# A vision-transformer layer on one core: weight casts moved into the transfers, four pieces of work put elsewhere

**Profiler page.** The page is one execution under the profiler, slowest core; times in us unless marked ns, Lnnn a source line. Parts: engine busy times, 40 slices in busy tenths (PEclk is TensorE's granted clock), DMA queues, the critical chain, the costliest instruction groups (busy, mean ns, idle before and its releaser), DMA issues.

```text
span 134.4 us, 5241 instructions
## 1 busy us (share of the span) xinstructions
PE 122.1 (91%) x2203; PEld 109.5 (82%) x2203; DVE 98.3 (73%) x245; ACT 88.7 (66%) x221; POOL 78.2 (58%) x86
## 2 busy tenths in 40 slices
PE   6998799999999999999989798999699999999910
PEld 2495699998978999998978687988699999999910
DVE  1497846795999968779998989783845696575582
ACT  0976974699898959599995766778342743727200
POOL 0004692609928769069683282959895746557622
PEclk9999999999999999999999999999999999999997
DMA  4999994000000000000000000000000001102022
GB/s 136 283 375 422 423 419 160 0 5 2 5 7 0 5 5 5 0 5 5 0 5 5 5 0 7 7 0 7 0 5 0 0 0 32 51 0 78 5 83 78
DMA packets 4344, 8.84 MB, mean 66 GB/s; under 512 B 480, under 2 KB 3168, under 8 KB 4320
## 3 DMA queue, kind: packets, MB, share of 16 engines
q1 hardware_dynamic: 3312, 7.57, 15.2%
q10 hardware_dynamic: 1008, 0.92, 2.1%
HBM read 7.43 MB, written 1.05 MB: 63 GB/s over the span
## 4 chain that ended last, share of the span: by engine, by line
PE 54%; DVE 15%; ACT 14%; issue 5%; DMA 4%; POOL 4%; SPq 2%; POOLq 1%; ACTq 0%; DVEq 0%
PE bank L765 48%; DMA raw<-in_wqkv 4%; POOL rs_y L303 2%; ACT qx L340 2%; ACT wx L340 2%; SPq L231 2%; PE bank L940 2%; ACT split_hi L340 2%; DVE sc L715 1%; ACT sc L451 1%; DVE hT_lo L605 1%; PE bank L962 1%; ACT lo_abs L434 1%; DVE qk_cos L642 1%; DVE o_norm L672 1%
## 5 line engine op out<-in xcount | busy, mean ns | idle before, releaser
L261 POOL TENSOR_TENSOR split_lo<-x_f,split_hi 128x256 fp32r<-128x256 f32 x39 | 29.1, 770 | 16.7 <-ACT split_hi L340 16.6
L303 POOL TENSOR_TENSOR rs_y<-var,minus_half 128x17 f32<-128x17 f32 (+2 forms) x10 | 25.4, 2536 | 10.6 <-DVE var L663 8.8
L340 ACT ACTIVATE split_hi<-x_f 128x256 fp32r<-128x256 f32 (+2 forms) x34 | 16.7, 503 | 8.2 <-DVE x_f L514 6.7
L765 PEld LDWEIGHTS bank<-kx,qx 64*64 64x64 f32 x512 | 15.6, 135 | 1.1 <-issue 0.5
L765 PE MATMUL bank<-kx,qx 64*64 64x32 f32 x512 | 16.4, 220 | 0.0
L371 ACT ACTIVATE x_f<-bank 128x256 f32<-128x256 f32 x24 | 9.0, 383 | 9.7 <-PE bank L765 9.7
L514 DVE TENSOR_TENSOR x_f<-x_f,bank 128x256 f32<-128x256 f32 x24 | 9.7, 417 | 6.4 <-ACT x_f L371 6.4
L765 PE MATMUL bank<-h1T_hi,gate_hi 128*128 128x256 f32 x48 | 13.4, 302 | 0.4 <-issue 0.4
L340 ACT ACTIVATE qx<-bank,small_sb 128x256 f32<-128x256 f32 x32 | 12.7, 509 | 0.0
L765 PE MATMUL bank<-h1T_hi,up_hi 128*128 128x256 f32 x48 | 12.5, 283 | 0.0
L765 PE MATMUL bank<-h1T_lo,gate_hi 128*128 128x256 f32 x48 | 12.5, 280 | 0.0
(11 more groups left out here) (108 smaller groups left out, 324.9 us busy)
## 6 DMA issues: line engine op xcount, KB each, us to landing
x_f<-in_x SPq DMA_DIRECT2D x3, 768.0 KB, 7.4
out_tokens<-x_f SPq DMA_DIRECT2D x7, 128.0 KB, 1.8
x_f<-in_x SPq DMA_DIRECT2D x6, 128.0 KB, 4.3
raw<-in_tok_w ACTq DMA_DIRECT2D x6, 128.0 KB, 4.5
raw<-in_wqkv SPq DMA_DIRECT2D x2, 384.0 KB, 5.9
raw<-in_w_gate SPq DMA_DIRECT2D x1, 768.0 KB, 9.0
raw<-in_w_up SPq DMA_DIRECT2D x1, 768.0 KB, 10.3
raw<-in_w_down SPq DMA_DIRECT2D x1, 768.0 KB, 9.9
```

Source lines behind the costliest of these rows:

```text
L261: return nc.gpsimd.tensor_tensor(dst, a, b, ALU.subtract)
L303: nc.gpsimd.tensor_tensor(rs_y[:, of], var[:, of], minus_half[:, of], ALU.pow).then_inc(roots_ready, 1)
L340: return nc.scalar.activation(dst, src, ACT.Copy, **kw)
L765: return nc.tensor.matmul(dst, a, b, start=first, stop=last)
```

**Old kernel.**

- median of three runs: 136.62 us (136.32 to 136.94)
- profiled execution: 136.47 us, its span 134.4 us
- TensorE busy: 122.1 us (91%)
- VectorE, ScalarE, GpSimd busy: 98.3, 88.7, 78.2 us
- mean granted clock of TensorE: 0.993
- gate, up, down weights: 768 KB each, issue to landing: 9.0, 10.3, 9.9 us
- the last of those three transfers issued by SyncE: 13.3 us into the span

**Computes.**

```python
h = einsum('nld,md->nlm', patchify(x), W) + b                      # 16 x 16 patches, 768 features
q, k = rope(h @ Wq), rope(h @ Wk); v = h @ Wv
probs = softmax(q @ k.T * hd ** -0.5)
w = probs[:, :, 0] - lam * probs[:, :, 1]
attn = w @ v
attn = attn * rsqrt(mean(attn * attn) + EPS) * subln_g * (1.0 - LAMBDA_INIT)
h = layernorm(h + attn @ Wo)
wg, wu, wd = (w.astype(float32) / 127.0 for w in (w_gate, w_up, w_down))   # int32 in HBM
h = layernorm(h + (silu(h @ wg.T) * (h @ wu.T)) @ wd.T)
```

**Modification.** The three transfers of the feed-forward weights are issued by GpSimd instead of SyncE, into float32 tiles from int32 in HBM, so the transfer casts; ScalarE's copy from int32 to float32 in place is gone. TensorE runs the w_lo terms of pair 1 (first half of the model dimension) in step -2 instead of -1. In step 6 the weight transposes stand ahead of the scores, with the wait that the shared bank then needs, and ScalarE's onT_f copy stands behind its wx masks. In step 5 the h1 transposes stand behind the output projection. The head variances of group 6 and their roots are made in step 7 and not in step 8.

```diff
-        ffn_i = [a.bitcast(I32) for a in ffn_f]
+        norm_last = (5,)
+        heads_early = 8
+        weights_first = (6,)
...
             if t == -2:
-                return (1, 0, ("hi",)), (1, 1, ("hi",))
+                return (1, 0, ("hi", "w_lo")), (1, 1, ("hi",))
             if t == -1:
-                return (1, 0, ("w_lo", "x_lo")), (1, 1, ("w_lo", "x_lo"))
+                return (1, 0, ("x_lo",)), (1, 1, ("w_lo", "x_lo"))
...
-            for n, w in enumerate((w_gate, w_up, w_down)):
...
-                sp.dma_start(ffn_i[n], w).then_inc(ffn_in[n], 16)
...
+            def head_roots(g):
+
+                pool.wait_ge(var_ready, variances_by(g + 1) + 1)
+                at_least(pool, on_ready, g)
+                nc.gpsimd.tensor_tensor(rs_y[:, 0:heads], var[:, 0:heads], minus_half[:, 0:heads], ALU.pow).then_inc(roots_ready, 1)
...
-                of = slice(0 if exists(t - 2) else heads, heads + 1 if exists(t - 4) else heads)
+                of = slice(0 if exists(t - 2) and t != heads_early else heads, heads + 1 if exists(t - 4) else heads)
...
+            def weights_in(n, w):
+
+                pool.dma_start(ffn_f[n], w).then_inc(ffn_in[n], 16)
...
             last.then_inc(x_lo_ready, 1)
+            weights_in(0, w_gate)
+            pool.wait_ge(first_hi_ready, 2 * k_tok)
+            pool.wait_ge(first_lo_ready, 2 * k_tok)
+            weights_in(1, w_up)
+            for ready in wqkv_hi_ready:
+                pool.wait_ge(ready, 1)
+            pool.wait_ge(wqkv_lo_ready, k_model)
+            weights_in(2, w_down)
...
-                for n in hidden_at.get(t, ()):
+                for n in hidden_at.get(t, ())[:2]:
+                    hidden_lo(n)
+                if t == heads_early - 1:
+                    head_roots(t - 1)
+                for n in hidden_at.get(t, ())[2:]:
                     hidden_lo(n)
...
-                copy(ffn_hi[w][:, piece], ffn_i[w][:, piece])
-                copy(ffn_f[w][:, piece], ffn_i[w][:, piece]).then_inc(ffn_hi_ready, 1)
+                copy(ffn_hi[w][:, piece], ffn_f[w][:, piece]).then_inc(ffn_hi_ready, 1)
...
-                if exists(t - 3):
+                if exists(t - 3) and t not in weights_first:
                     output_rows(t - 3)
                 if exists(t - 1):
...
                     masked(wx, wT_ps.rearrange("p (n s) -> p n s", s=seq), odd_mask, 2, wx_ready)
+                if t in weights_first:
+                    output_rows(t - 3)
...
-                if exists(t - 5) and t < last_step:
+                if exists(t - 5) and t < last_step and t not in norm_last:
                     norm_hi(t - 5)
...
                     projected(t - 3)
+                if t in norm_last:
+                    norm_hi(t - 5)
...
+            def head_variances(g):
+
+                dve.wait_ge(sq_ready, g + 1)
+                need(mark(nc.vector.tensor_reduce(var[:, 0:heads], o_sq[:, g % 2, :].rearrange("p (h d) -> p h d", d=vd),
+                                                  AX_X, ALU.add)))
+                nc.vector.tensor_scalar(var[:, 0:heads], var[:, 0:heads], 1.0 / vd, EPS, ALU.mult, ALU.add).then_inc(var_ready, 1)
...
-                rms, norm = exists(t - 2), exists(t - 4)
+                rms, norm = exists(t - 2) and t != heads_early, exists(t - 4)
...
-                    dve.wait_ge(roots_ready, t - 1)
+                    dve.wait_ge(roots_ready, t - 1 if t < heads_early else t)
...
                 run(ending, 3)
+                if t == heads_early - 1:
+                    head_variances(t - 1)
                 take(hidden_at.get(t, ())[2:], ending)
...
-                pe.wait_ge(wx_ready, min(t + 2, groups))
+                pe.wait_ge(wx_ready, min(t + 3 if t + 3 in weights_first else t + 2, groups))
...
             def opening(t):
+                if t in weights_first:
+                    weight_transposes(t - 1)
                 if exists(t):
                     scores(t)
...
-                if exists(t - 1):
+                if exists(t - 1) and t not in weights_first:
                     weight_transposes(t - 1)
...
-                if exists(t - 5) and t < last_step:
+                if exists(t - 5) and t < last_step and t not in norm_last:
                     norm_transposes(t - 5)
...
                 if exists(t - 3):
                     output_projection(t - 3)
+                if t in norm_last:
+                    norm_transposes(t - 5)
```

**Forecast.** TensorE was taken as the bound, so the change could win at most its few short waits: 0.65 + 0.5 us less about 0.1 us is 1.05 us, hence 135.55 us; predicted 135.5 us, range 134.7 to 136.7.

**After the run.** New time over old: 0.9875, so faster.

The changed kernel takes 135.05 us (135.01 to 135.30, four runs) where the kernel before takes 136.78 us beside it (136.32 to 136.98): a ratio of 0.9875, 95% interval 0.9852 to 0.9898, which is 1.7 us (1.4 to 2.0). The profiled execution took 135.30 us, its span is 133.5 us. TensorE is busy for as long as before, 122.1 us; ScalarE for 84.9 us instead of 88.7. The granted clock is 1.00 (2.4 GHz) in every stretch up to 129 us in both kernels and falls only after TensorE's last matmul, so it has no part in this.

What follows compares the result with a forecast made beforehand.

Steps and rivals of the forecast that it cites:

- Six matmuls moved ahead: Pair 1's w_lo matmuls, about 0.7 us, fill TensorE's 0.7 us wait for qk_cos; counted as 0.65 us gained.
- The casts: Six ScalarE copies of 0.84 us go; ScalarE isn't the limit, but the early 0.7 us can be kept; no own term.
- h1 transposes and weight transposes moved: Steps 5 and 6: TensorE's waits for v_all (0.6 us) and wx (0.8 us) go; about 0.5 us carried into step 7.
- The early power: Group 6's wide power ahead of step 7's last two low-part subtractions: no gain expected, 1.1 us wait for o_norm stays.
- the extra variance instructions on VectorE: Added variance work on VectorE, taken off the gain as a cost of about 0.1 us.
- The gate weights landing late: Landing after 23 us delays ScalarE's copies: 4 us less some 2 us slack, 137.5 us; slower overall given 0.13.

**Why the prediction was right, and where it was not.**

The main cause of the gain: ScalarE no longer copies the gate weights from int32 to float32 ahead of the exponential of step 1, and six matmuls now fill a wait of TensorE in step -2. With the copies put back the kernel went from a ratio of 0.9875 to 0.9935, 0.8 us; with the matmuls put back to 0.9924, 0.67 us; with these two parts alone it stood at 0.9881. (Ratios are to the time of the kernel before, 136.8 us.) The two returns account for 1.49 of the 1.73 us. The rest of the change is not needed for the gain; what is left, 0.24 us, is not resolved, and moving the issue of the transfers to GpSimd alone, without the rest of the change, was not timed.

- **Six matmuls moved ahead, 0.65 us.** They were to fill the 0.7 us in which TensorE waited for qk_cos. Right: 0.67 us by undoing them, 0.74 us between the projections and the scores of group 0 in the traces.
- **The casts: "that engine isn't the limit", and no term of their own.** This step failed. The six copies were priced at nothing, and removing them is the largest term. The forecast did see that they stand ahead of the exponentials, but took that for something that only keeps the first gain. In fact the projections of step 2 already stood 0.6 us behind the low part of the tokens, with or without the earlier start, since both ends of that wait move with it: 3.22 us from scores to projections before, 3.25 us with the copies alone put back, 2.62 us in the changed kernel. With the copies of the gate weights alone put back the kernel was as slow (0.9944) as with all six (0.9935), and the first of those two copies fell into ScalarE's idle time; so it is the one in front of the exponential of step 1, and not ScalarE's total.
- **Why it was missed.** The forecast held that the change can win at most what TensorE's listed waits hold. It read them from the list of its matmuls, which has nothing between 36 and 42 us in which 0.60 us was lost. The matmuls there overlap in the records, so that the first four transposes cover the gap; the rows of the weight loads show 0.3 and 0.4 us. The Trainium skill, Perfetto Trace Analysis, section "Tensor Engine Instruction (MATMUL, LD_WEIGHTS)", says that the profiler estimates a TensorE instruction's end from its size. This trace agrees: the rope transposes of step 2 are given 0.66 us in four matmuls before and 0.60 us in the changed kernel, while the next matmul starts 0.78 us after the start of the first of them before, and only 0.36 us after it once nothing is waited for.
- **h1 transposes and weight transposes moved, 0.5 us.** The forecast kept 0.5 of the 1.4 us that TensorE waited for v_all and wx, since the masks for the next scores wait for the exponential. This step failed too, the other way: with both put back the kernel was no slower (0.9849 against 0.9875), although TensorE's waits of 0.6 and 0.8 us came back. The 0.8 us wait for wx was not on the path: the next scores, the transposes of o_norm and the branch wait for what VectorE, ScalarE and GpSimd make from the end of the scores of step 6. The 0.6 us wait was on it, but behind the weight transposes that now stand ahead of those scores they start only 0.39 us earlier, and a pause in the middle of them takes that back in the traces, 2.47 us instead of 2.06. The flag for the branch comes 68.56 us after the projections of group 0 in one order and 68.55 us in the other. One trace with the two moves has no such pause, that of the kernel with the six matmuls put back: its first hidden tile comes 41.06 us after the projections of step 2, against 41.38 us with the two moves put back. So by that trace about 0.3 us of the 0.5 us is there, and the pause, which the forecast did not have, takes it. What causes the pause is open.
- **The early power, nothing.** The power for the head norm of group 6 was moved ahead of two subtractions on GpSimd, and 0.1 us was taken off for the extra variance instructions on VectorE. Right as far as the runs resolve: 0.0018 with it put back, within the intervals. The wait for o_norm fell from 1.1 to 0.7 us, and 0.3 us came up ahead of it for the product of a hidden tile, since the two variance instructions stand before that product on VectorE. From the first hidden tile to those transposes it is 13.71 us before and 13.79 us after, about the 0.1 us that was taken off.
- **The gate weights landing late, 137.5 us.** As a way to a slower kernel they were to land after 23 us and hold up ScalarE. Did not come: the transfer was issued at 15.9 us and landed 5.1 us later, at 21.0 us, and ScalarE's copy of it began at 22.25 us, directly behind the work ahead of it.

So the time came out near the forecast, 135.05 against 135.5 us, for a reason that is half another one: 0.5 us that was expected from steps 5 and 6 did not come, and 0.8 us that was expected from nowhere did. That the two misses offset each other, so that the total fits, is luck.

What stays open: the cause of TensorE's pauses in the middle of groups, whether the early power is worth a quarter of a microsecond, and 0.2 to 0.8 us between the 1.20 us that the two traces account for and the 1.4 to 2.0 us of the timed runs.

**What to carry to other kernels.**

A wait of an engine that overlaps its work in the records can be missing from its list of waits: measure from start to start between two fixed points of its list, and read the weight loads beside the matmuls. A copy on an engine that is 66% busy can be the dearest work of a kernel if it stands in the list ahead of the one instruction that a chain waits for; ask what is behind it, not how busy the engine is. And a wait that is taken away from the busiest engine can be worth nothing: here the one for wx, since another chain sets when the next inputs are there.

**What the runs showed of the hardware.**

**Casting transfers cost GpSimd little, and the last of them landed no later than without the cast.** Timeline of GpSimd in the changed kernel:

```profile
15.90 0.74 POOL L306 DMA_DIRECT2D raw<-in_w_gate  x1
16.63 0.54 POOL L306 DMA_DIRECT2D raw<-in_w_up  x1
17.16 0.55 POOL L306 DMA_DIRECT2D raw<-in_w_down  x1
```

The three landed 5.1, 7.7 and 9.1 us after their issue, and all transfers together moved 412 GB/s in the slice from 20.0 to 23.4 us. Issued from the same place without the cast, with the copies put back, they took 0.73, 0.54 and 0.53 us of GpSimd and landed after 5.0, 6.1 and 9.1 us: one of the three was slower with the cast. The Trainium skill, DMA: Bandwidth & Descriptors, section "Anatomy of one DMA — SWDGE (gpsimd) path", gives 2.0 us and the bytes over 436 GB/s for a transfer issued by GpSimd; an estimate from that page is 3.8 us for one of these, and the first, with others beside it, took 5.1 us here.

**TensorE paused in the middle of a group of small matmuls.** The pause of 0.69 us in the weighted values of step 6 falls after the same 71 matmuls in every kernel in which the wait for wx ahead of it is gone (0.37 to 0.77 us), and it is in none of the three kernels that keep that wait (the kernel before, steps 5 and 6 put back, the two parts alone). One of 0.34 to 0.89 us falls after the first 101 in step 7 in the changed kernel and in all six kernels made from it; in the kernel before the same group takes 1.45 us in one row, where it takes 1.26 us in the steps without a pause. No result ends it and no other engine is its releaser. That it hangs on the place in the list and not on the time makes the supply of instructions a candidate; that is argued, and no run here tests it.
